# Expert tiles of a mixture-of-experts stage: loop of groups with ten expert numbers at a time, against 40 tiles written out with one number each and three tiles in flight

## The chip, the core and the metric

The kernel runs on one core of a Trainium2 chip. The metric is the device time of one launch in microseconds (us). The kernel before took 883.25 us, the median of 3 runs (881.26 to 885.95). The profile is of one further execution.

## The reference

Two layers over 8 sequences of 512 tokens with 128 features, all float32. Layer 0 has causal attention with low-rank scores and then a feed-forward part of 8 experts; layer 1 has a time mixing (a scan over the tokens) and a small inner network. The change touches only the experts of layer 0:

```python
normed = _layernorm(hidden_states, ln_w, ln_b)
xf = normed.reshape(-1, h)                       # 4096 tokens of 128
top_idx = jnp.argmax(xf @ router_w, axis=-1)     # one of 8 experts for each token
top_score = jax.nn.sigmoid(jnp.max(logits, axis=-1))
def body(acc, ew):
    g, u, d, e = ew
    w = jnp.where(top_idx == e, top_score, 0.0)[:, None]
    xe = xf * w
    hmid = jax.nn.silu(xe @ g) * (xe @ u)
    return (acc + hmid @ d, None)
shared = jax.nn.silu(xf @ sh_gate) * (xf @ sh_up) @ sh_down
moe_out = (routed + shared).reshape(b, s, h)
```

## The kernel before

The program is a chain of blocks: attention, then `moe`, then `mixing`. Each block is written by hand as one instruction stream per engine, with semaphores between them, and a block ends when all engines have arrived (the barrier stands at L1088).

`moe` norms the tokens, computes the router's logits, and sorts the tokens by expert: every token gets a row in `sorted_in` (in device memory), such that each tile of 128 rows belongs to a single expert. With 32 blocks of tokens and 8 experts there are 40 tiles (`TILES`). GpSimd scatters the rows by 32 indirect DMAs (L1178), while TensorE computes the shared expert. The number of the expert of each tile lies in `expert_i`, a row of 40 integers in SBUF.

Then come the 40 tiles, the part that is changed. For tile t:

- SyncE loads its rows into `tin` (8 buffers, L1115) and stores each pair of results to `sorted_out` (L1109);
- TensorE turns them (`turn_in`, L1260) and ScalarE scales them into `tn` (`n_of`, L1377);
- TensorE multiplies by the gate and up weights of the tile's expert, 512 columns wide (`up`, two matmuls, L1267). The weight is addressed by a register that holds the expert's number;
- ScalarE takes the tanh (`tanh_of`, L1384) and VectorE makes the hidden values in two steps (`hidden`, L1522 and L1527);
- TensorE turns them (`turn_hidden`, two matmuls, L1275), ScalarE copies them into `thT` (`hidden_of`, L1391), and TensorE multiplies by the down weights of the expert (`down`, four matmuls, L1285), which are addressed by the same register;
- VectorE copies the result into `tout` (`output`, L1536).

TensorE's order within step t is turn_in(t+2), up(t+1), turn_hidden(t), down(t-1). `tn`, `tth`, `tsil`, `thid` and the banks `TIN` and `TGU` have two buffers each, so up(t+1) is the last large piece between up(t) and turn_hidden(t), which needs what ScalarE and VectorE make of up(t). The 40 steps are five groups of eight (`GROUP`): the first and the last group are written out, the three between them are a loop on each engine (`Fori`). At the start of each group TensorE's sequencer executes one load instruction (L1292) which fetches 9 or 10 expert numbers from `expert_i` into registers; one more such load, of one number, stands ahead of the first up. The sequencer is in order: what stands behind the load in TensorE's stream is issued after it.

Of the kernel before, what the change touches and what calls it, by code (L numbers as in the profile page):

```python
# [953 lines left out]
def moe(nc, sb, sem, ps, xT, ident, neghalf, mod, col, a, shg_w, shu_w, shd_w, router_w,  # L954
# [10 lines left out]
    ZT = 10  # L965

# [45 lines left out]
    tn = [sb(f"tn{p}", [D, P]) for p in range(2)]  # L1012
    tth = [sb(f"tth{p}", [P, HID]) for p in range(2)]
    tsil = [sb(f"tsil{p}", [P, HID]) for p in range(2)]
    thid = [sb(f"thid{p}", [P, HID]) for p in range(2)]
# [7 lines left out]
    TIN, TGU = [ps[:, 5, 0:P], ps[:, 6, 0:P]], [ps[:, 0, :], ps[:, 1, :]]  # L1023
    THT, TY = [ps[:, 2, 0:HID], ps[:, 3, 0:HID]], [ps[:, 4, 0:D], ps[:, 7, 0:D]]
# [53 lines left out]
    def tile_steps(eng, step):  # L1078

        for k in range(GROUP):  # L1080
            step(k, k, 0)
        with eng.Fori(1, TILES // GROUP - 1) as i:
            for k in range(GROUP):
                step(GROUP * i + k, k, i)
        for k in range(GROUP):
            step(TILES - GROUP + k, k, TILES // GROUP - 1)

    with nc.Block() as block:  # L1088
        @block.sync
        def _(sp):  # L1090
            for dst, src in ((gu_w[:, :, 0:HID], a["L0_ffn_gate_w"].rearrange("e p f -> p e f")),
                             (gu_w[:, :, HID:], a["L0_ffn_up_w"].rearrange("e p f -> p e f")),
                             (down_w[:, :, :, :], a["L0_ffn_down_w"].rearrange("e (c p) f -> p e c f", p=P))):
                sp.dma_start(dst, src).then_inc(weights_loaded, 16)

            sp.wait_ge(zero_ready, 1)
            for z in range(TILES // ZT):
                sp.dma_start(sorted_in[z * ZT * P:(z + 1) * ZT * P, :].rearrange("(p n) f -> p n f", p=P),
                             zeros[:]).then_inc(zeroed, 16)

            def store(t, k):

                half = (k // 2) % 2
                wait_apart(sp, t_out, t + 2, passed)
                if isinstance(t, int):
                    dst = sorted_out[t * P:(t + 2) * P, :]
                else:
                    dst = sorted_out[bass.ds(t * P, 2 * P), :]
                sp.dma_start(dst.rearrange("(n p) f -> p n f", p=P), tout[half][:]).then_inc(t_stored[half], 16)  # L1109

            def step(t, k):
                if late(t, GROUP):
                    wait_apart(sp, t_hid, t - GROUP + 1, passed)
                src = sorted_in[t * P:(t + 1) * P, :] if isinstance(t, int) else sorted_in[bass.ds(t * P, P), :]
                sp.dma_start(tin[k][:], src).then_inc(t_loaded[k], 16)  # L1115
                if k % 2 and late(t, GROUP + 1):
                    store(t - GROUP - 1, k - 1)

            sp.wait_ge(scattered, 16 * BLOCKS)
            for t in range(GROUP):  # L1120
                step(t, t)
            with sp.Fori(1, TILES // GROUP) as i:
                for k in range(GROUP):
                    step(GROUP * i + k, k)
            for t in range(TILES - GROUP, TILES, 2):
                store(t, t % GROUP)
            for half in range(2):
                sp.wait_ge(t_stored[half], 16 * (TILES // 4))
# [53 lines left out]
        def _(pe):  # L1182
# [71 lines left out]
            def turn_in(t, k):  # L1254
                two = k % 2
                if isinstance(t, int):
                    pe.wait_ge(t_loaded[k], 16 * (t // GROUP + 1))
                if late(t, 2):
                    pe.wait_ge(t_n, t - 1)
                pe.transpose(TIN[two], tin[k][:, 0:D], ident[:]).then_inc(t_in, 1)  # L1260

            def up(t, k, e):
                pe.wait_ge(t_n, t + 1)
                if late(t, 2):
                    pe.wait_ge(t_hid, t - 1)
                w = gu_w[:, one(e), :].rearrange("p o f -> p (o f)")
                pe.matmul(TGU[k % 2], tn[k % 2][:], w, start=True, stop=True).then_inc(t_gu, 1)  # L1267

            def turn_hidden(t, k):
                two = k % 2  # L1270
                pe.wait_ge(t_hid, t + 1)
                if late(t, 2):
                    pe.wait_ge(t_hT, t - 1)
                for c in range(HC):
                    last = pe.transpose(THT[two][:, cols(c)], thid[two][:, cols(c)], ident[:])  # L1275
                last.then_inc(t_turned, 1)

            def down(t, k, e):
                two = k % 2
                pe.wait_ge(t_hT, t + 1)  # L1280
                if late(t, 2):
# [6 lines left out]
            expert_regs = [pe.alloc_register(f"expert{j}") for j in range(GROUP + 2)]  # L1288

            def load_experts(t0, n):  # L1290

                pe.reg_load(expert_regs[:n], expert_i[0:1, t0:t0 + n] if isinstance(t0, int)  # L1292
                            else expert_i[0:1, bass.ds(t0, n)])
                return [pe.snap(r, min_val=0, max_val=E - 1) for r in expert_regs[:n]]

            pe.wait_ge(weights_loaded, 48)
            pe.wait_ge(route, EXPERTS_READY)
            pe.wait_ge(shared_added, B)
            turn_in(0, 0)
            turn_in(1, 1)  # L1300
            up(0, 0, load_experts(0, 1)[0])

            def group(i, first_group, last_group):

                t = GROUP * i
                lo = 0 if first_group else -1
                experts = load_experts(t + lo, GROUP + (0 if last_group else 1) - lo)
                for k in range(GROUP):
                    if not (last_group and k >= GROUP - 2):
                        n = (k + 2) % GROUP  # L1310
                        if not isinstance(t, int):
                            pe.wait_ge(t_loaded[n], 16 * (i + 1 + (k + 2) // GROUP))
                        turn_in(t + k + 2, n)
                    if not (last_group and k == GROUP - 1):
                        up(t + k + 1, (k + 1) % GROUP, experts[k + 1 - lo])
                    turn_hidden(t + k, k)
                    if not (first_group and k == 0):
                        down(t + k - 1, (k - 1) % GROUP, experts[k - 1 - lo])
                if last_group:
                    down(t + GROUP - 1, GROUP - 1, experts[GROUP - 1 - lo])  # L1320

            group(0, True, False)
            with pe.Fori(1, TILES // GROUP - 1) as i:
                group(i, False, False)
            group(TILES // GROUP - 1, False, True)

        @block.scalar
        def _(act):
# [43 lines left out]
            def n_of(t, k):  # L1372
                two = k % 2
                act.wait_ge(t_in, t + 1)
                if late(t, 2):
                    act.wait_ge(t_gu, t - 1)
                act.activation(tn[two][:], TIN[two], ACT.Identity, bias=col("ln_b"), scale=col("ln_w")).then_inc(t_n, 1)  # L1377

            def tanh_of(t, k):
                two = k % 2  # L1380
                act.wait_ge(t_gu, t + 1)
                if late(t, 2):
                    act.wait_ge(t_sil, t - 1)
                act.activation(tth[two][:], TGU[two][:, 0:HID], ACT.Tanh, scale=tin[k][:, D:D + 1]).then_inc(t_th, 1)  # L1384

            def hidden_of(t, k):
                two = k % 2
                act.wait_ge(t_turned, t + 1)
                if late(t, 2):
# [3 lines left out]
            def tile(t, k, i):  # L1393
                if not (isinstance(t, int) and t + 2 >= TILES):
                    n_of(t + 2, (k + 2) % GROUP)
                if not (isinstance(t, int) and t + 1 >= TILES):
                    tanh_of(t + 1, (k + 1) % GROUP)
                hidden_of(t, k)

            n_of(0, 0)  # L1400
            n_of(1, 1)
            tanh_of(0, 0)
            tile_steps(act, tile)

        @block.vector
        def _(dve):
# [112 lines left out]
            def hidden(t, k):  # L1519
                two = k % 2  # L1520
                dve.wait_ge(t_th, t + 1)
                dve.scalar_tensor_tensor(tsil[two][:], tth[two][:], 1.0, TGU[two][:, 0:HID], ALU.add,  # L1522
                                         ALU.mult).then_inc(t_sil, 1)
                dve.wait_ge(t_sil, t + 1)
                if late(t, 2):
                    dve.wait_ge(t_turned, t - 1)
                dve.scalar_tensor_tensor(thid[two][:], tsil[two][:], tin[k][:, D + 1:D + 2], TGU[two][:, HID:],  # L1527
                                         ALU.mult, ALU.mult).then_inc(t_hid, 1)

            def output(t, k, i):  # L1530
                half, two = (k // 2) % 2, k % 2
                dve.wait_ge(t_down, t + 1)
                if two == 0 and late(t, 4):

                    dve.wait_ge(t_stored[half], 16 * (GROUP // 4 * i + k // 4))
                dve.tensor_copy(tout[half][:, two, :], TY[two]).then_inc(t_out, 1)  # L1536

            def tile(t, k, i):
                if not (isinstance(t, int) and t + 1 >= TILES):
                    hidden(t + 1, (k + 1) % GROUP)  # L1540
                if late(t, 1):
                    output(t - 1, (k - 1) % GROUP, i)

            hidden(0, 0)
            tile_steps(dve, tile)
            output(TILES - 1, GROUP - 1, TILES // GROUP - 1)

# [415 lines left out]
```

## Time and profile before

| | |
|---|---|
| median of 3 runs | 883.25 us (881.26 to 885.95) |
| the profiled execution's own time | 883.53 us |
| its span, first to last instruction | 881.8 us |
| TensorE busy | 704.4 us (80%) |
| VectorE, ScalarE, GpSimd busy | 564.0, 426.3, 265.4 us |
| granted TensorE clock, mean | 0.897 |
| the 40 expert tiles, first turn_in to last output | 556.76 to 652.56 us |

In the rows, PE is TensorE's matmuls and PEld its weight loads, DVE is VectorE, ACT ScalarE, POOL GpSimd, SP SyncE. A `q` behind the name means the engine's sequencer (PEldq is TensorE's). A granted clock of 1.00 is 2.4 GHz, 0.50 is 1.2 GHz; a value between them is a mean over a stretch with both. "[idle before <-releaser]" is the time for which the engine had nothing to do and what ended it; "issue" means that it waited for nothing that the profile shows.

### The profile page before, as it was taken

How to read it: one execution, taken by the hardware profiler on the slowest of the kernel's cores; microseconds unless marked ns; L12 is line 12 of the kernel's file. 1: busy time of each engine (PE TensorE's matmuls, PEld its weight loads, DVE VectorE, ACT ScalarE, POOL GpSimd, SP SyncE). 2: the span in 40 equal slices, each digit the busy share in tenths (PEclk: the TensorE clock that was granted, in tenths of full speed). 3: DMA queues.
4: the chain of work that ended last, by engine and by line, in shares of the span. 5: the costliest groups of instructions: out<-in, count | busy, mean ns of one | idle time of the engine just before them, and what ended most of it. 6: DMA issues, size and time to landing. Idle time of an engine off the chain costs nothing. (4 is left out here: it accounts for less than half of the span.)

```text
span 881.8 us, 14380 instructions
## 1 busy us (share of the span) xinstructions
PE 704.4 (80%) x4297; PEld 407.0 (46%) x4328; DVE 564.0 (64%) x1214; ACT 426.3 (48%) x788; POOL 265.4 (30%) x372
## 2 busy tenths in 40 slices
PE   3447999999987999999666689877855577878876
PEld 3224565656554666665356534444532233333332
DVE  4347787877774777772168588444434778888870
ACT  0101667676754666667433222444432236666665
POOL 5403213121210303000154257000014466666440
PEclk9986999999997999999856599998886669999999
DMA  5023231313131222200070011221110000000000
GB/s 111 18 96 108 78 105 59 99 61 102 59 99 36 76 83 79 69 30 2 11 255 1 0 38 53 64 59 50 48 43 12 13 12 24 25 24 21 13 15 24
DMA packets 42605, 47.92 MB, mean 54 GB/s; under 512 B 7008, under 2 KB 35568, under 8 KB 42544
## 3 DMA queue, kind: packets, MB, share of 16 engines
q1 hardware_dynamic: 38000, 42.65, 15.4%
q0 software_dynamic: 2496, 4.42, 1.7%
q8 instruction: 37, 0.61, 0.3%
q10 hardware_dynamic: 2048, 0.05, 0.2%
q14 instruction: 24, 0.20, 0.1%
HBM read 30.83 MB, written 15.88 MB: 53 GB/s over the span
## 5 line engine op out<-in xcount | busy, mean ns | idle before, releaser
L888 DVE TENSOR_REDUCE nmax<-ps 128x4 f32<-128x512 f32 (+2 forms) x192 | 196.4, 1041 | 79.1 <-PE ps L609 40.6
L817 ACT ACTIVATE PR<-ps 128x512 f32<-128x512 f32 x320 | 172.6, 598 | 64.1 <-PE ps L633 41.7
L607 PE MATMUL ps<-Ks,Qs 72*128 72x384 bf16 (+3 forms) x512 | 116.0, 313 | 15.7 <-DMA Ks<-qk_parts 12.4
L629 PE MATMUL ps<-Qs,Ks 75*128 75x512 bf16 (+3 forms) x512 | 111.0, 300 | 9.0 <-issue 7.4
L652 PE MATMUL ps<-PR,Vg 128*32 128x512 f32 (+3 forms) x1024 | 77.7, 445 | 3.6 <-issue 3.6
L1725 PE MATMUL ps<-relu,Wc 128*128 128x512 f32 x128 | 66.8, 628 | 14.3 <-ACT relu L1794 13.7
L609 PE MATMUL ps<-mask,identb 128*128 128x128 bf16 (+1 forms) x322 | 77.3, 240 | 0.0
L607 PEld LDWEIGHTS ps<-Ks,Qs 72*128 72x128 bf16 x512 | 45.3, 101 | 51.2 <-issue 24.5
L1656 POOL DMA_INDIRECT back<-sorted_out,pos_i x32 | 33.7, 1054 | 110.6 <-POOLq L1088 102.1
L629 PEld LDWEIGHTS ps<-Qs,Ks 75*128 75x128 bf16 x512 | 45.0, 98 | 28.2 <-issue 9.0
L652 PEld LDWEIGHTS ps<-PR,Vg 128*32 128x32 f32 x1024 | 31.0, 111 | 47.0 <-issue 41.8
L1267 PE MATMUL ps<-gu_w,tn 128*128 x80 | 49.2, 701 | 0.6 <-ACT tn L1377 0.4
L1794 ACT ACTIVATE relu<-s_mlp,b1p,w1p 128x512 f32<-128x512 f32 x64 | 49.0, 805 | 0.0
L1522 DVE SCALAR_TENSOR_TENSOR tsil<-tth,ps 128x256 f32<-128x256 f32 x40 | 16.9, 421 | 50.0 <-ACT tth L1384 50.0
L1786 ACT ACTIVATE xnt<-ps,nmean_t,rstd_t 128x128 f32<-128x128 f32 x64 | 24.1, 456 | 49.8 <-POOL nmean_t L1675 49.8
L796 ACT ACTIVATE yT<-ps 128x512 f32<-128x512 f32 x32 | 19.1, 597 | 54.0 <-PE ps L652 54.0
L574 POOL COPY Vg<-V 128x128 f32<-128x128 f32 x32 | 9.3, 290 | 115.4 <-PE ps L652 115.4
L1725 PEld LDWEIGHTS ps<-relu,Wc 128*128 128x128 f32 x128 | 21.0, 191 | 43.0 <-ACT relu L1794 34.9
L609 PEld LDWEIGHTS ps<-mask,identb 128*128 128x128 bf16 x352 | 35.7, 101 | 9.0 <-issue 7.0
L1178 POOL DMA_INDIRECT sorted_in<-rows,pos_i x32 | 31.3, 979 | 22.4 <-DVE later L1493 13.0
L533 POOL TENSOR_SCALAR rstd_a<-mv_a 128x4 f32<-128x4 f32 x8 | 1.8, 229 | 118.3 <-DVE mv_a L858 118.3
L560 POOL CAST part<-full 128x512 bf16<-128x512 f32 x16 | 9.8, 612 | 84.3 <-ACT full L784 84.3
(268 smaller groups left out, 1431.0 us busy)
## 6 DMA issues: line engine op xcount, KB each, us to landing
Qs<-qk_parts SPq DMA_DIRECT2D x96, 96.0 KB
Ks<-qk_parts SPq DMA_DIRECT2D x96, 96.0 KB
qk_parts<-part SPq DMA_DIRECT2D x16, 384.0 KB, 3.2
sorted_in<-zeros_m SPq DMA_DIRECT2D x4, 660.0 KB, 8.3
tin<-sorted_in SPq DMA_DIRECT2D x40, 66.0 KB, 1.8
sorted_out<-tout SPq DMA_DIRECT2D x20, 128.0 KB, 1.8
x_in<-in_L_attn_x_dram SPq DMA_DIRECT2D x8, 256.0 KB, 2.7
out_dram<-y_out SPq DMA_DIRECT2D x8, 256.0 KB, 2.3
```

Of the source, the lines that this page charges most:

```text
L607: pe.matmul(banks[:, k, j, :], Qs[par][0:STACK, h, ib * P:(ib + 1) * P], Ks[par][0:STACK, h, 0:n], start=(j == 0), stop=False, skip_group_ ...
L609: last = pe.matmul(banks[:, k, :, n - P:n], identb[:], mask4[:, 0:per, :], start=False, stop=True, skip_group_check=True)
L629: pe.matmul(bank[:, at:at + T - jb * P], Ks[par][0:MAX_ROW + NPART, h, jb * P:(jb + 1) * P], Qs[par][0:MAX_ROW + NPART, h, jb * P:T], star ...
L652: last = pe.matmul(Y[32 * hh:32 * hh + 32, jb * P:T], Vg[odd][:, jb, hh, :], PR[odd][:, hh, at:at + n], start=(jb == 0), stop=(jb == NB - ...
L817: act.activation(dst, src, ACT.Exp).then_inc(exp_done, 1)
L888: dve.tensor_reduce(dst, banks, AX_X, ALU.max, negate=True).then_inc(max_taken, 1)
L1178: pool.indirect_dma_start(sorted_in, bass.IndirectOffsetOnAxis(pos_i[:, n:n + 1], 0), rows[:, n, :], None).then_inc(scattered, 16)
L1267: pe.matmul(TGU[k % 2], tn[k % 2][:], w, start=True, stop=True).then_inc(t_gu, 1)
L1656: pool.indirect_dma_start(back[b % 2][:, n, :], None, sorted_out, bass.IndirectOffsetOnAxis(pos_i[:, NB * b + n:NB * b + n + 1], 0)).then_ ...
L1725: pe.matmul(O2, Wc[:, p, :], r[p % RR][:], start=(p == 0), stop=(p == HP - 1)).then_inc(relu_used, 1)
L1786: last = act.activation(xn[k][:, n, :], NORM_IN[k][:, n * P:(n + 1) * P], ACT.Identity, bias=nmean[k][:, n:n + 1], scale=rstd[k][:, n:n + 1])
L1794: act.activation(r[p % RR][:], units[:], ACT.Relu, bias=b1p[:, p:p + 1], scale=w1p[:, p:p + 1]).then_inc(relu_ready, 1)
```

## The change

- The loop over groups is gone on every engine: all 40 tiles are written out, with constants in the waits and addresses.
- TensorE's sequencer loads one expert number per tile, 40 load instructions of one number each, into 40 registers. The load for tile t+3 stands behind up(t+2).
- Three tiles are in flight (`AHEAD = 3`): TensorE's step is turn_in(t+3), up(t+2), turn_hidden(t), down(t-1); ScalarE's is n_of(t+3), tanh_of(t+2), hidden_of(t); VectorE's is hidden(t+2), output(t-1). `tn`, `tth`, `tsil`, `thid` and the bank `TGU` have three buffers; `TIN` has one instead of two, so that turn_in(t) waits for n_of(t-1).
- SyncE's order of loads and stores stays as it was, written out.

The core of the diff, for TensorE:

```diff
-    TIN, TGU = [ps[:, 5, 0:P], ps[:, 6, 0:P]], [ps[:, 0, :], ps[:, 1, :]]
-    THT, TY = [ps[:, 2, 0:HID], ps[:, 3, 0:HID]], [ps[:, 4, 0:D], ps[:, 7, 0:D]]
+    TGU = [ps[:, 0, :], ps[:, 1, :], ps[:, 2, :]]
+    TIN = ps[:, 3, 0:P]
+    THT, TY = [ps[:, 4, 0:HID], ps[:, 5, 0:HID]], [ps[:, 6, 0:D], ps[:, 7, 0:D]]
...
+            def turn_in(t):
+                pe.wait_ge(t_loaded[t % GROUP], 16 * (t // GROUP + 1))
+                if t >= 1:
+                    pe.wait_ge(t_n, t)
+                pe.transpose(TIN, tin[t % GROUP][:, 0:D], ident[:]).then_inc(t_in, 1)
+
+            def up(t, e):
                 pe.wait_ge(t_n, t + 1)
-                if late(t, 2):
-                    pe.wait_ge(t_hid, t - 1)
+                if t >= AHEAD:
+                    pe.wait_ge(t_hid, t - AHEAD + 1)
...
-            expert_regs = [pe.alloc_register(f"expert{j}") for j in range(GROUP + 2)]
-
-            def load_experts(t0, n):
-
-                pe.reg_load(expert_regs[:n], expert_i[0:1, t0:t0 + n] if isinstance(t0, int)
-                            else expert_i[0:1, bass.ds(t0, n)])
-                return [pe.snap(r, min_val=0, max_val=E - 1) for r in expert_regs[:n]]
...
-            group(0, True, False)
-            with pe.Fori(1, TILES // GROUP - 1) as i:
-                group(i, False, False)
-            group(TILES // GROUP - 1, False, True)
+            def load_expert(t):
+                r = pe.alloc_register(f"expert{t}")
+                pe.reg_load([r], expert_i[0:1, t:t + 1])
+                experts.append(pe.snap(r, min_val=0, max_val=E - 1))
+
+            load_expert(0)
             pe.wait_ge(shared_added, B)
+            for t in range(AHEAD):
+                turn_in(t)
+                if t:
+                    up(t - 1, experts[t - 1])
+                    load_expert(t)
+            for t in range(TILES + 1):
+                if t + 3 < TILES:
+                    turn_in(t + 3)
+                if t + 2 < TILES:
+                    up(t + 2, experts[t + 2])
+                if t + 3 < TILES:
+                    load_expert(t + 3)
+                if t < TILES:
+                    turn_hidden(t)
+                if t >= 1:
+                    down(t - 1, experts[t - 1])
```

## Rows read from the trace of the kernel before

**Rows 1.** The page: span, TensorE busy, its granted clock in 40 slices.
```profile
span 881.8 us, 14380 instructions
...
PE 704.4 (80%) x4297; PEld 407.0 (46%) x4328; DVE 564.0 (64%) x1214; ACT 426.3 (48%) x788; POOL 265.4 (30%) x372
...
PEclk9986999999997999999856599998886669999999
```

**Rows 2.** The page's groups: busy, mean ns, idle before; the next block's first work.
```profile
L1656 POOL DMA_INDIRECT back<-sorted_out,pos_i x32 | 33.7, 1054 | 110.6 <-POOLq L1088 102.1
```

**Rows 3.** Stretches of four tiles (length, busy by engine, PEclk, DMA share, GB/s).
```profile
572.36:584.35 11.99, 9.08 (x39) 5.38 (x37) 4.61 (x13) 5.17 (x14) 0.00 (x0) 0.86 0.20 54
584.35:591.31 6.96, 6.96 (x38) 4.35 (x37) 4.21 (x12) 4.68 (x13) 0.00 (x0) 1.00 0.24 66
591.31:604.49 13.18, 9.87 (x38) 5.87 (x37) 4.50 (x13) 5.01 (x13) 0.00 (x0) 0.74 0.16 46
604.49:611.40 6.91, 6.91 (x39) 4.36 (x38) 4.32 (x12) 4.69 (x13) 0.00 (x0) 1.00 0.25 67
611.40:624.56 13.16, 10.04 (x39) 6.17 (x38) 4.41 (x12) 4.99 (x14) 0.00 (x0) 0.74 0.17 46
631.59:642.91 11.32, 8.89 (x38) 5.48 (x37) 4.52 (x13) 5.03 (x14) 0.00 (x0) 0.85 0.16 43
```

**Rows 4.** TensorE's waits in the tile stage: us in total, times, longest.
```profile
PE ps L1260 <- issue: 11.6, 4, 3.3
```

**Rows 5.** The register loads by line (ns min/median/max, first and last start).
```profile
L1292 PEldq TENSOR_LOAD <-expert_i x6: 501/2476/2660, 557.1 to 633.2; - x6
...
L1292 PEldq TENSOR_LOAD <-expert_i x1: 501/501/501, 557.1 to 557.1; - x1
...
L1292 PEldq TENSOR_LOAD <-expert_i x1: 867/867/867, 557.9 to 557.9; - x1
...
L1292 PEldq TENSOR_LOAD <-expert_i x1: 2371/2371/2371, 633.2 to 633.2; - x1
```

**Rows 6.** Timeline of TensorE, start and us: stage begin, and second group boundary's tiles.
```profile
557.89 2.07 PE L1267 MATMUL ps<-gu_w,tn 128*128 x2 [0.43 <-ACT tn L1377]
559.76 0.42 PE L1260 MATMUL ps<-ident,tin 128*128 128x128 f32 x1
...
596.53 0.47 PE L1260 MATMUL ps<-ident,tin 128*128 128x128 f32 x1 [3.31 <-issue]
...
600.00 0.42 PE L1260 MATMUL ps<-ident,tin 128*128 128x128 f32 x1
```

**Rows 7.** Timeline of all engines, two tiles at full clock.
```profile
586.20 1.02 PE L1267 MATMUL ps<-gu_w,tn 128*128 x2
...
587.13 0.20 PEld L1275 LDWEIGHTS ps<-ident,thid 128*128 128x128 f32 x2 [0.73 <-DVE thid L1527]
...
587.26 0.47 ACT L1384 ACTIVATE tth<-ps,tin 128x256 f32<-128x256 f32 x1 [0.40 <-PE ps L1267]
...
587.88 0.27 PE L1260 MATMUL ps<-ident,tin 128*128 128x128 f32 x1
...
588.23 0.48 DVE L1527 SCALAR_TENSOR_TENSOR thid<-tsil,tin,ps 128x256 f32<-128x256 f32 x1
...
588.76 0.25 PEld L1275 LDWEIGHTS ps<-ident,thid 128*128 128x128 f32 x2 [0.56 <-DVE thid L1527]
...
589.53 0.27 PE L1260 MATMUL ps<-ident,tin 128*128 128x128 f32 x1
```

**Rows 8.** TensorE's sequencer ahead of a slow up, and that up.
```profile
L1282 PEldq EVENT_SEMAPHORE  x1: 51/51/51, 580.4 to 580.4; - x1
...
L1273 PEldq EVENT_SEMAPHORE  x1: 51/51/51, 581.2 to 581.2; - x1
...
580.18 1.79 PE L1267 MATMUL ps<-gu_w,tn 128*128 x2
```

**Rows 9.** The tile loads: KB each, us from issue to landing.
```profile
tin<-sorted_in SPq DMA_DIRECT2D x40, 66.0 KB, 1.8
```

More of the change, by code:

```diff
@@ L965, in moe @@
     ZT = 10
+    AHEAD = 3
     sorted_in = nc.dram_tensor("sorted_in", (TILES * P, ROW), F32, kind="Internal").ap()
@@ L1011, in moe @@
     tin = [sb(f"tin{k}", [P, ROW]) for k in range(GROUP)]
[L1012 to L1015, printed above, removed]
+    tn = [sb(f"tn{p}", [D, P]) for p in range(AHEAD)]
+    tth = [sb(f"tth{p}", [P, HID]) for p in range(AHEAD)]
+    tsil = [sb(f"tsil{p}", [P, HID]) for p in range(AHEAD)]
+    thid = [sb(f"thid{p}", [P, HID]) for p in range(AHEAD)]
     thT = [sb(f"thT{p}", [P, HC, P]) for p in range(2)]
@@ L1076, in shared_steps @@
         step(B, 0, False, True)
[L1078 to L1086, printed above, removed]
     with nc.Block() as block:
@@ L1099, in _, with store @@
                              zeros[:]).then_inc(zeroed, 16)
[L1101 to L1117, printed above, removed]
-            sp.wait_ge(scattered, 16 * BLOCKS)
[L1120 to L1124, printed above, removed]
+            def store(t):
+                half = (t // 2) % 2
+                sp.wait_ge(t_out, t + 2)
+                sp.dma_start(sorted_out[t * P:(t + 2) * P, :].rearrange("(n p) f -> p n f", p=P),
+                             tout[half][:]).then_inc(t_stored[half], 16)
+            sp.wait_ge(scattered, 16 * BLOCKS)
+            for t in range(TILES):
+                if t >= GROUP:
+                    sp.wait_ge(t_hid, t - GROUP + 1)
+                sp.dma_start(tin[t % GROUP][:], sorted_in[t * P:(t + 1) * P, :]).then_inc(t_loaded[t % GROUP], 16)
+                if t % 2 and t >= GROUP + 1:
+                    store(t - GROUP - 1)
             for t in range(TILES - GROUP, TILES, 2):
-                store(t, t % GROUP)
+                store(t)
             for half in range(2):
@@ L1251, in _, with turn_hidden, down @@
             shared_steps(pe, shared)
[L1254 to L1257, printed above, removed]
-                if late(t, 2):
-                    pe.wait_ge(t_n, t - 1)
-                pe.transpose(TIN[two], tin[k][:, 0:D], ident[:]).then_inc(t_in, 1)
-            def up(t, k, e):
+            def turn_in(t):
[4 more added lines that the diff above has]
+            def up(t, e):
                 pe.wait_ge(t_n, t + 1)
-                if late(t, 2):
-                    pe.wait_ge(t_hid, t - 1)
+                if t >= AHEAD:
+                    pe.wait_ge(t_hid, t - AHEAD + 1)
                 w = gu_w[:, one(e), :].rearrange("p o f -> p (o f)")
-                pe.matmul(TGU[k % 2], tn[k % 2][:], w, start=True, stop=True).then_inc(t_gu, 1)
-            def turn_hidden(t, k):
-                two = k % 2
+                pe.matmul(TGU[t % AHEAD], tn[t % AHEAD][:], w, start=True, stop=True).then_inc(t_gu, 1)
+            def turn_hidden(t):
+                two = t % 2
                 pe.wait_ge(t_hid, t + 1)
-                if late(t, 2):
+                if t >= 2:
                     pe.wait_ge(t_hT, t - 1)
                 for c in range(HC):
-                    last = pe.transpose(THT[two][:, cols(c)], thid[two][:, cols(c)], ident[:])
+                    last = pe.transpose(THT[two][:, cols(c)], thid[t % AHEAD][:, cols(c)], ident[:])
                 last.then_inc(t_turned, 1)
-            def down(t, k, e):
-                two = k % 2
+            def down(t, e):
+                two = t % 2
                 pe.wait_ge(t_hT, t + 1)
-                if late(t, 2):
+                if t >= 2:
                     pe.wait_ge(t_out, t - 1)
@@ L1299, in _ @@
[L1299 to L1320, printed above, removed]
@@ L1322, in _ @@
-            group(0, True, False)
-            with pe.Fori(1, TILES // GROUP - 1) as i:
-                group(i, False, False)
-            group(TILES // GROUP - 1, False, True)
+            experts = []
+            def load_expert(t):
[3 more added lines that the diff above has]
+            load_expert(0)
+            pe.wait_ge(shared_added, B)
+            for t in range(AHEAD):
[3 more added lines that the diff above has]
+                    load_expert(t)
@@ L1369, in _, with n_of, tanh_of, hidden_of @@
             shared_steps(act, shared)
-            def n_of(t, k):
-                two = k % 2
+            def n_of(t):
                 act.wait_ge(t_in, t + 1)
[L1375 to L1380, printed above, removed]
-                act.wait_ge(t_gu, t + 1)
[L1382 to L1387, printed above, removed]
+                if t >= AHEAD:
+                    act.wait_ge(t_gu, t - AHEAD + 1)
+                act.activation(tn[t % AHEAD][:], TIN, ACT.Identity, bias=col("ln_b"),
+                               scale=col("ln_w")).then_inc(t_n, 1)
+            def tanh_of(t):
+                act.wait_ge(t_gu, t + 1)
+                if t >= AHEAD:
+                    act.wait_ge(t_sil, t - AHEAD + 1)
+                act.activation(tth[t % AHEAD][:], TGU[t % AHEAD][:, 0:HID], ACT.Tanh,
+                               scale=tin[t % GROUP][:, D:D + 1]).then_inc(t_th, 1)
+            def hidden_of(t):
+                two = t % 2
                 act.wait_ge(t_turned, t + 1)
-                if late(t, 2):
+                if t >= 2:
                     act.wait_ge(t_down, t - 1)
                 act.activation(thT[two][:].rearrange("p c n -> p (c n)"), THT[two], ACT.Copy).then_inc(t_hT, 1)
[L1393 to L1403, printed above, removed]
+            n_of(0)
+            n_of(1)
+            tanh_of(0)
+            n_of(2)
+            tanh_of(1)
+            for t in range(TILES):
+                if t + 3 < TILES:
+                    n_of(t + 3)
+                if t + 2 < TILES:
+                    tanh_of(t + 2)
+                hidden_of(t)
         @block.vector
@@ L1516, in _, with hidden, output @@
             shared_steps(dve, shared)
-            def hidden(t, k):
-                two = k % 2
+            def hidden(t):
+                own = t % AHEAD
                 dve.wait_ge(t_th, t + 1)
-                dve.scalar_tensor_tensor(tsil[two][:], tth[two][:], 1.0, TGU[two][:, 0:HID], ALU.add,
+                dve.scalar_tensor_tensor(tsil[own][:], tth[own][:], 1.0, TGU[own][:, 0:HID], ALU.add,
                                          ALU.mult).then_inc(t_sil, 1)
                 dve.wait_ge(t_sil, t + 1)
-                if late(t, 2):
-                    dve.wait_ge(t_turned, t - 1)
-                dve.scalar_tensor_tensor(thid[two][:], tsil[two][:], tin[k][:, D + 1:D + 2], TGU[two][:, HID:],
+                if t >= AHEAD:
+                    dve.wait_ge(t_turned, t - AHEAD + 1)
+                dve.scalar_tensor_tensor(thid[own][:], tsil[own][:], tin[t % GROUP][:, D + 1:D + 2], TGU[own][:, HID:],
                                          ALU.mult, ALU.mult).then_inc(t_hid, 1)
-            def output(t, k, i):
-                half, two = (k // 2) % 2, k % 2
+            def output(t):
+                half, two = (t // 2) % 2, t % 2
                 dve.wait_ge(t_down, t + 1)
-                if two == 0 and late(t, 4):
-                    dve.wait_ge(t_stored[half], 16 * (GROUP // 4 * i + k // 4))
+                if two == 0 and t >= 4:
+                    dve.wait_ge(t_stored[half], 16 * (t // 4))
                 dve.tensor_copy(tout[half][:, two, :], TY[two]).then_inc(t_out, 1)
[L1538 to L1546, printed above, removed]
+            hidden(0)
+            hidden(1)
+            for t in range(TILES + 1):
+                if t + 2 < TILES:
+                    hidden(t + 2)
+                if t >= 1:
+                    output(t - 1)
 def mixing(nc, out, sb, sem, ps, xT, ident, neghalf, mod0, mod, col, Wmix, WoR, Win2, Wc, w1p, b1p, gcst, pos_i,
```

## The prediction

> **What bounds the kernel now.** I read the page first, for how much of the span each engine works and where TensorE's clock falls. TensorE is busy for 80% of the span, more than any other engine, and its granted clock sags in several slices; four of them lie in the stage of the 40 expert tiles, three quarters of the way through [rows 1]. The groups of the page then say whether time saved in this stage reaches the end: the first work of the next block, GpSimd's gather at L1656, waited 102.1 us for the barrier of this block and for nothing else [rows 2]. So the end of the tile stage sets when everything behind it starts, and a microsecond taken out of it is a microsecond of the span. The stage runs from 556.76 to 652.56, 95.8 us for 40 tiles, 2.4 us each.
>
> Next the stretches of four tiles. Two kinds alternate. Inside a group four tiles take 6.96 and 6.91 us, 1.735 us each, with TensorE busy all the time at a granted clock of 1.00. Across a group boundary four tiles take 11.99, 13.18, 13.16 and 11.32 us, and the clock is 0.74 to 0.86 [rows 3]. The waits name what begins each of these: TensorE stood idle for 11.6 us in 4 pieces, the longest 3.3, until "issue", at the first turn_in of a group [rows 4]. The register loads fill exactly this place. The four of the later groups lie around the median 2476 ns, up to 2660 [rows 5]: TensorE's sequencer is in order, so nothing behind the load is issued. After the pause the tiles are slow: from 596.53 to 600.00 one takes 3.47 us [rows 6] instead of 1.735, because the pause took the clock down to 1.2 GHz for some microseconds.
>
> **Inside a group** the bound is mixed. In the timeline, up(t) is followed by its weight load of turn_hidden only when VectorE's thid is there: the load waited 0.73 and 0.56 us for it, and the matmul behind the second of them starts close to the end of up. The periods between turn_ins alternate accordingly: 587.88 to 589.53 is 1.65 us, where TensorE's own work sets the pace, and the ones with a visible wait take up to 1.79 [rows 7]. TensorE's work for a tile by itself is therefore 1.64 us.
>
> **Part 1: the five group loads go.** What they cost, pause and slow tiles together, is the four boundary stretches less sixteen ordinary tiles: 11.99 + 13.18 + 13.16 + 11.32 = 49.65 us, less 16 x 1.735 = 27.8, gives 21.9 us [rows 3]. The fifth, at the start of the first group, took 0.87 us and ran beside up(0) [rows 5, 6]; it is worth nothing.
>
> **Part 2: forty loads of one number come.** The trace has one load of a single number: 0.50 us [rows 5]. The price in the middle of the stage isn't in the trace and has to be bounded. Below: nine numbers once took 867 ns, so a number may cost as little as 0.1 us. Above: nine numbers took 2371 ns at the last group, 2.7 times as much as at the first. If that is a price of the place and not of the count, one number could cost 2.4 us. Between them I take 0.50, for it is the only row of the same size, and the other rows lie on a line with it: from 1 number (501) to 9 (2371) is 234 ns each, and one number more brings it to about 2.6 us, where the three loads of ten lie. The odd one is the 867. I keep both ends for the range.
>
> The Trainium skill ("Runtime: NRT & Kernel Launch", Instruction fetch mechanics) puts a register load at about 200 ns per register, bulk loads included; the slope of 234 ns agrees with it, and by it a single load stays small.
>
> Then: is a load of 0.50 us seen at all? It stands behind up(t+2), the longest piece of TensorE's work (0.85 us of the 1.64 by the start of the next piece, 587.13 less 586.20 less the wait). What counts is how far the sequencer runs ahead. In a slow tile it passed the wait of a down at 580.4 and that of the next turn_hidden at 581.2, having issued four downs, a turn_in and two ups in between, all while the up of 580.18 was running [rows 8]. So issuing a tile costs the sequencer about 0.8 us, and it may be most of a tile ahead. With the load and the move behind it (0.1 us, estimated) a tile needs 0.8 + 0.5 + 0.1 = 1.4 us of sequencer, under TensorE's 1.64. The cover is thus 0.75 us deep: a load up to about that costs nothing, and each 0.1 us above it costs 0.1 us a tile, 4 us in all. The first group's load shows such cover at work: up(0) starts at 557.89, a load of 0.87 us starts at 557.9, and the next turn_in starts at 559.76, when up(0) has left the array [rows 5, 6]. Priced at nothing, and if the cover is gone at 0.5 us a tile.
>
> The Trainium skill has a rule that speaks against this part: "DMA: Bandwidth & Descriptors" (Latency and other measured facts) gives a floor of about 600 ns to such a load, which the compiler spreads over several values. The 501 ns row lies under that floor. By the page 40 floors are 24 us, an estimate, and would eat the gain if none of it were covered; that case is a rival below, worked from the row.
>
> **Part 3: three tiles in flight.** turn_hidden(t) now has up(t+1) and up(t+2) ahead of it, so the chain up, tanh, tsil, thid (587.26 to 588.71 in rows 7) gets a whole tile more. The wait for thid goes, and the period falls from 1.735 to 1.64: some 35 full-speed tiles by 0.095 is 3.3 us. What could be late next: ScalarE, busy 4.68 us in four tiles of 6.96, 1.17 a tile, and VectorE with 1.05 [rows 3]; both under 1.64. TIN has a single bank: turn_in(t+4) waits for n_of(t+3), whose turn_in came one period earlier and which needs, ScalarE's queue included, about 1 us. Covered. Queued behind a late turn_in would be up, the load, turn_hidden and down, so it would be felt. Tile loads land in 1.8 us [rows 9] with SyncE five tiles or more ahead; covered. At the fill one up more stands before the first turn_hidden, at the end one tile less is left behind the last up. I take it as nothing, within 1.5 us.
>
> **Sum.** 21.9 + 3.3 = 25.2 us off. The profiled execution took 883.53 us, 0.28 above the median of the runs, so the two may be used alike: 883.5 - 25.2 = 858.3, say 858. Its own range is 853 to 864.
>
> **Rivals.** (A) The loads are seen: each of about 38 in the steady part adds its 0.50 and a move, 0.54 us, because waits keep the sequencer from running ahead. For it: turn_hidden must be issued after the load, and up before it waits for n_of. Against: the cover of 0.87 us at up(0). 38 x 0.54 = 20.5 us, so 858.3 + 20.5 = 879.
>
> (B) The other side: the price is of the place, about 2.4 us whatever the count. For it: nine numbers at 867 ns in one place and 2371 in another. Against: the single one at 501 and the line through the other sizes. Then a tile takes the sequencer 0.8 + 2.4 + 0.1 = 3.3 us, TensorE is idle half of it, and falls to 1.2 GHz, where its own work needs 3.47 us [rows 6]. With 3.4 us for 37 tiles and 7 for the ends the stage takes 133 us, 37 more than the 95.8: 920 us. It loses gain from 0.75 us a load on, and it is slower than before from 2.4 - 0.9 = 1.5 us on.
>
> (C) The single TIN bank or ScalarE's order costs 0.2 us a tile: 40 x 0.2 = 8 us, 866. For it, the buffer that is lost; against, the busy times above.
>
> **Chances.** Forecast 0.70, C 0.08, A 0.10, B 0.12. What a measurement of this kernel can tell from no change is about 0.5%, 4.4 us. A at 879 lies on that border, so I split it: faster 0.82, same 0.06, slower 0.12. The range is 852 to 878: it leaves out B and half of A at the top, and a little below the forecast's own range.
>
> **What would show it.** Part 1: no idle of 3 us before turn_in, and a granted clock of 1.00 from the first microseconds of the stage to its end. Part 2: 40 TENSOR_LOADs of about 0.5 us and no "issue" idle on TensorE behind up. Part 3: turn_in to turn_in at 1.64 us, no weight load of turn_hidden that waits for thid, and a stage of 70 to 71 us. A TENSOR_LOAD of 1 us or more, or a clock below 1.00 in the middle of the stage, would prove me wrong.

## The result, and the profile after

The changed kernel takes 855.26 us in the median of 4 runs (854.77 to 859.07), against 883.1 for the kernel before: a ratio of 0.969 (95% interval 0.965 to 0.973), 27.8 us less. Forecast were 858 and 25 less. The profiled execution took 855.57 us.

The page's head answers to [rows 1]:

```profile
span 853.4 us, 14188 instructions
...
PE 693.2 (81%) x4327; PEld 405.3 (47%) x4327; DVE 562.7 (66%) x1214; ACT 426.0 (50%) x788; POOL 266.0 (31%) x372
...
PEclk9997799999998999999985559999976779999999
```

The stage runs from 555.57 to 625.05 us, 69.5 us where it was 95.8. The windows of its stretches (columns as in [rows 3]) show no pause any more behind the start. The first 5.83 us run at a mean clock of 0.71 (0.70 in the kernel before); after them it is 1.00 throughout. 8 tiles from 574.67 take 13.08 us, 1.635 each:

```profile
555.57:561.40 5.83, 5.18 (x12) 2.35 (x13) 1.34 (x4) 2.58 (x7) 0.00 (x0) 0.71 0.35 79
...
574.67:587.75 13.08, 13.08 (x74) 8.87 (x73) 8.82 (x24) 9.65 (x26) 0.00 (x0) 1.00 0.33 87
587.75:618.82 31.07, 31.07 (x173) 21.06 (x172) 20.95 (x57) 22.93 (x59) 0.00 (x0) 1.00 0.31 77
```

In TensorE's timeline, which answers to [rows 7], no piece has an idle time before it (the middle of the stage is shown):

```profile
580.55 0.38 PE L1254 MATMUL ps<-ident,thid 128*128 128x128 f32 x2
580.77 0.61 PE L1264 MATMUL ps<-down_w,thT 128*128 x4
581.22 0.27 PE L1239 MATMUL ps<-ident,tin 128*128 128x128 f32 x1
581.32 1.02 PE L1246 MATMUL ps<-gu_w,tn 128*128 x2
582.18 0.38 PE L1254 MATMUL ps<-ident,thid 128*128 128x128 f32 x2
...
582.85 0.27 PE L1239 MATMUL ps<-ident,tin 128*128 128x128 f32 x1
```

The loads by line, which answer to [rows 5], and the only wait of turn_hidden's weight load for thid that is left (it had 21.4 us in 32 pieces before, read from the trace of before in the same view):

```profile
L1273 PEldq TENSOR_LOAD <-expert_i x40: 295/300/500, 550.9 to 618.3; - x40
```

```profile
PEld ps L1254 <- DVE thid L1495: 0.2, 1, 0.2
```

The two spans differ by 28.4 us: 26.3 in the stage, 1.2 ahead of it (556.76 less 555.57) and 0.8 behind it (229.2 less 228.4). The last two are not the change's: over the traces of kernels with the same code ahead, the stage began anywhere from 552.8 to 558.0 us.

### The profile page after: what moved, and what is told of

The parts are those of the page before. It is cut to its first block and busy times, and to the rows that moved or that the text cites. A ratio compares the mean times of both kernels' runs of the same rounds, so it can differ in the third digit from the quotient of the medians.

```text
span 853.4 us, 14188 instructions
## 1 busy us (share of the span) xinstructions
PE 693.2 (81%) x4327; PEld 405.3 (47%) x4327; DVE 562.7 (66%) x1214; ACT 426.0 (50%) x788; POOL 266.0 (31%) x372
## 5 line engine op out<-in xcount | busy, mean ns | idle before, releaser
L607 PE MATMUL ps<-Ks,Qs 72*128 72x384 bf16 (+3 forms) x512 | 119.2, 319 | 13.5 <-DMA Ks<-qk_parts 12.2
L609 PE MATMUL ps<-mask,identb 128*128 128x128 bf16 (+2 forms) x352 | 90.6, 257 | 0.0
L1246 PE MATMUL ps<-gu_w,tn 128*128 x80 | 42.6, 616 | 0.0
L639 PE MATMUL ps<-maskT,identb 128*128 128x256 bf16 x128 | 35.4, 276 | 0.0
```

What stands on the lines that cost most here:

```text
L607: pe.matmul(banks[:, k, j, :], Qs[par][0:STACK, h, ib * P:(ib + 1) * P], Ks[par][0:STACK, h, 0:n], start=(j == 0), stop=False, skip_group_ ...
L609: last = pe.matmul(banks[:, k, :, n - P:n], identb[:], mask4[:, 0:per, :], start=False, stop=True, skip_group_check=True)
L639: last = pe.matmul(bank.rearrange("p (k n) -> p k n", k=4)[:, 0:4:3, :], identb[:], maskT[:], start=False, stop=True, skip_group_check=True)
L1246: pe.matmul(TGU[t % AHEAD], tn[t % AHEAD][:], w, start=True, stop=True).then_inc(t_gu, 1)
```

## Experiments

All kernels but two start from the changed one. "Period" is turn_in to turn_in in TensorE's timeline, "stage" the time from the first turn_in to the end of the last output, in one profiled execution. The first expectation calls the changed kernel's stage 68.9 us, because it ends it 0.6 us earlier, at 624.44. In the edits, `...` marks lines that are left out.

**Two tiles in flight.**

```diff
-    AHEAD = 3
+    AHEAD = 2
...
-                if t + 3 < TILES:
-                    turn_in(t + 3)
-                if t + 2 < TILES:
-                    up(t + 2, experts[t + 2])
...
+                if t + AHEAD < TILES:
+                    turn_in(t + AHEAD)
+                if t + AHEAD - 1 < TILES:
+                    up(t + AHEAD - 1, experts[t + AHEAD - 1])
...
```

ScalarE's and VectorE's orders are shifted by one tile likewise.

> The changed kernel, written out and with one number per load, but with two tiles in flight instead of three. Theory (the pauses of the group loads and the slow clock behind them were the large part, the wait for thid the small one): turn_in to turn_in goes from 1.635 back to about 1.73 us, the clock stays at 1.00, the stage is about 4 us longer than the changed kernel's 68.9, time 859 to 860. Rival (it is the third tile that covers the loads): with two in flight the load of 0.30 us is seen in every tile, 0.3 to 0.4 x 40 = 12 to 16 us, time 867 to 871.

860.07 us (859.71 to 862.08), stage 73.3. Periods alternate between 1.63 and 1.78, mean 1.71, at a clock of 1.00. The wait for thid is back, once a tile. In the kernel before it was:

```profile
PEld ps L1275 <- DVE thid L1527: 21.4, 32, 1.2
```

and here:

```profile
PEld ps L1254 <- DVE thid L1493: 27.1, 40, 1.2
```

The third tile is worth 73.3 - 69.5 = 3.8 us (forecast 3.3), and it is not what hides the loads: the rival, 12 to 16 us, falls.

**The loop kept, loads of one number.**

```diff
-                experts = load_experts(t + lo, GROUP + (0 if last_group else 1) - lo)
+                experts = load_experts(t + lo, 2 - lo)
...
                         up(t + k + 1, (k + 1) % GROUP, experts[k + 1 - lo])
+                    if k < GROUP - (2 if last_group else 1):
+                        r, at = expert_regs[k + 2 - lo], t + k + 2
+                        pe.reg_load([r], expert_i[0:1, at:at + 1] if isinstance(t, int)
+                                    else expert_i[0:1, bass.ds(at, 1)])
+                        experts.append(pe.snap(r, min_val=0, max_val=E - 1))
```

> The kernel before, its loop and two tiles in flight kept; only the load of ten numbers at a group's start becomes a load of three, and each further number is loaded by itself behind the up that stands before its own. Theory (the loop itself costs nothing): a load of three takes 0.3 + 2 x 0.26 = 0.8 us, a pause under 1 us at four boundaries, no fall of the clock, time 859 to 863. Rival (the loop's branch, register arithmetic or re-fetched instructions were part of the pause): pauses of 1.5 us or more remain at the boundaries behind a branch, with slow tiles after some of them, 868 or more.

866.56 us (864.1 to 869.02), stage 80.5: above the theory's range, below the rival's. Of the stage's 95.8 us, 15.3 went with the shape of the loads alone, and the clock stayed at 1.00 over the boundaries:

```profile
588.00:594.00 6.00, 4.70 (x24) 2.80 (x23) 2.57 (x8) 2.69 (x8) 0.00 (x0) 1.00 0.31 85
604.50:611.00 6.50, 5.17 (x25) 2.83 (x24) 3.14 (x9) 3.42 (x9) 0.00 (x0) 1.00 0.22 60
```

The period over a boundary is 2.78 to 3.28 us and the one behind it up to 2.1. The loads of three took 0.82 to 1.00 us, more than the 0.8 expected. Between the last register operation of the tile and the load 0.30 to 0.62 us pass, in which the sequencer executes the loop's arithmetic, a branch (0.22 and 0.23 us where it is taken) and an address. The last step, 80.5 - 73.3 = 7.2 us, is therefore mixed. The four loads of three last 3.7 us in sum; the other 3.5 are put down to the loop by subtraction, and no run separates the two.

**No loads.** The expert of a tile is a constant, its lookup is left out.

```diff
-                r = pe.alloc_register(f"expert{t}")
-                pe.reg_load([r], expert_i[0:1, t:t + 1])
-                experts.append(pe.snap(r, min_val=0, max_val=E - 1))
+                experts.append(t // 5)
```

> The changed kernel without any load of expert numbers: tile t takes the weights of expert t // 5, a constant, so the lookup of the tile's expert is left out. Theory (40 loads are covered completely): 855, the same as the changed kernel within 1 us, turn_in to turn_in still 1.635 us. Rival (they are covered in part, 0.1 us a tile is seen): 851.

855.76 us (853.66 to 858.63), stage 69.2 against 69.5, period 1.635 in both. The forty loads cost nothing in the steady part.

**Loads of eight.**

```diff
+                if t % GROUP:
+                    return
+                regs = [pe.alloc_register(f"expert{t + j}") for j in range(GROUP)]
+                pe.reg_load(regs, expert_i[0:1, t:t + GROUP])
...
```

> The changed kernel, written out and with three tiles in flight, but the numbers come in five loads of eight, one ahead of every eighth tile. Theory (price by the count: 0.3 us and 0.26 for each further number, 2.1 us; the sequencer is about 1 us ahead of TensorE): four pauses of about 1 us each on TensorE, too short for the clock to fall, 859 to 861. Rival 1 (three tiles in flight cover a bulk load): 855. Rival 2 (a pause of 1 us is enough for the clock to fall): four times 1 + 2.5 us, 869.

856.2 us (853.72 to 856.58), stage 69.4. The time is that of rival 1, but for another reason: the loads themselves are cheap (the first of the program took 0.79 us, the others 0.59 to 0.60).

```profile
L1275 PEldq TENSOR_LOAD <-expert_i x5: 590/596/786, 552.0 to 608.0; - x5
```

Eight numbers in 0.59 us, where ten had taken 2.6 and nine 2.37 or 0.87 [rows 5]. Neither the count nor the place in the stage explains that. What differs is the number at which the load starts, and the kernel around it. The next two runs separate these.

**Ten from an odd start, three in flight.**

```diff
+                lo, hi = max(t - 1, 0), min(t + GROUP + 1, TILES)
+                pe.reg_load(extra[:t - lo] + regs + extra[1:1 + hi - t - GROUP], expert_i[0:1, lo:hi])
```

> The changed kernel (written out, three tiles in flight) with the kernel before's shape of load: ten numbers from the one before a group's first on (7, 15, 23; nine from 31), the surplus ones into spare registers. In the run before this one eight numbers from 8, 16, 24 and 32 on took 0.59 us; in the kernel before ten from 7 on took 2.6. Theory (the start decides the price, an odd start costs 0.24 us for each number): the four loads take 2.4 to 2.6 us again; the sequencer is about 1 us ahead, so TensorE pauses about 1.5 us four times, short enough for the clock to stay: 860 to 862. If the clock falls as in the kernel before: 865 to 870. Rival (what made them slow was the loop, or two tiles in flight, and not the start): 0.6 to 0.9 us a load and 856.

862.27 us (859.62 to 865.97), stage 75.4. The loads take 2.41 to 2.43 us (nine: 2.17), near the 2.58 to 2.66 (nine: 2.37) of the kernel before; the four periods with one are 3.11, 3.12, 3.17 and 3.00. TensorE's timeline and the clock over the first:

```profile
565.57 1.02 PE L1246 MATMUL ps<-gu_w,tn 128*128 x2
567.80 0.41 PE L1254 MATMUL ps<-ident,thid 128*128 128x128 f32 x2 [1.20 <-issue]
```

```profile
561.00:578.00 17.00, 15.80 (x86) 10.35 (x85) 10.71 (x30) 11.38 (x29) 0.00 (x0) 1.00 0.25 64
```

Loads of the same shape cost 21.9 us in the kernel before (by [rows 3]), of which TensorE was idle for 11.6 [rows 4]. The other 10 were nearly all tiles at a low clock, as behind the third of its pauses:

```profile
616.40:622.00 5.60, 5.54 (x13) 3.12 (x14) 1.10 (x3) 1.77 (x4) 0.00 (x0) 0.50 0.04 14
```

Here they cost 75.4 - 69.5 = 5.9: four pauses of 1.1 to 1.3 us (4.8 in sum), and no slow tiles behind them, for the clock stayed at 1.00. Two things changed together, the shorter pause and the clock: of the 16 us between 21.9 and 5.9, some 7 are idle time and some 9 slow tiles.

**The loop with loads from a multiple of eight.**

```diff
+                    pieces = [(-1, 1), (0, GROUP)] + ([] if last_group else [(GROUP, 1)])
+                    for off, n in pieces:
+                        s = t + off
+                        pe.reg_load(expert_regs[off + 1:off + 1 + n], expert_i[0:1, s:s + n] if isinstance(t, int)
+                                    else expert_i[0:1, bass.ds(s, n)])
```

> The kernel before, loop and two tiles in flight kept; each later group's load of ten numbers is split into one (the tile before the group), eight (the group's own, starting at a multiple of eight) and one (the tile after it). Theory (start decides): 0.3 + 0.6 + 0.3 = 1.2 us of loads instead of 2.6, pauses of about 1.6 us, no fall of the clock, 866 to 869. Rival (the count decides): 2.4 us or more in sum, the clock falls, 880 or more.

869.64 us (868.03 to 872.05), just above the theory's range, stage 83.0. TensorE pauses for up to 2.23 us at a boundary, and the clock stays at 1.00:

```profile
593.91 0.32 PE L1260 MATMUL ps<-ident,tin 128*128 128x128 f32 x1 [2.23 <-issue]
```

```profile
590.00:597.00 7.00, 4.78 (x22) 2.44 (x21) 3.05 (x9) 2.90 (x8) 0.00 (x0) 1.00 0.19 48
```

The same ten numbers, in three loads of about 0.31, 0.75 and 0.31 us instead of one of 2.6, take 12.8 us off the old stage; the rival that the count decides falls. Eight numbers took 0.74 to 0.88 in this kernel and 0.59 in the written-out one. That is open; the loop's addresses are not the reason, for the 0.88 is the last group's, whose address is a constant.

Nor do the registers explain the dear loads. In the kernel before nine numbers go into the same nine registers twice: from 0 on in 867 ns, from 31 on in 2371 [rows 5].

**Shapes of loads.** A list of sixteen further loads behind the last down showed nothing: the trace holds forty loads and none of the sixteen, whose registers nobody reads.

> The changed kernel with sixteen more loads behind the last down, for their durations alone: (first number, count) = (0,1) (1,1) (0,2) (1,2) (0,4) (1,4) (0,8) (1,8) (2,8) (4,8) (8,8) (0,9) (8,9) (31,9) (7,10) (8,10). Theory (start decides): 0.30 for one number wherever it lies; eight from 0 or 8 in 0.6, nine from 0 or 8 in 0.87, ten from 8 near 1.1; from 1, 7 and 31 about 0.24 for each number, 2.0 to 2.6. Rival (stage decides): here, with TensorE idle, all loads of a count cost the same.

It took 856.09 us. So the shapes went into the stage itself:

```diff
+                n = dict([(0, 2), (2, 2), (4, 1), (5, 2), (7, 1), (8, 4), (12, 4), (16, 2), (18, 4), (22, 1), (23, 1), (24, 8), (32, 1), (33, 4), (37, 3)]).get(t)
+                if n is None:
+                    return
+                regs = [pe.alloc_register(f"expert{t + j}") for j in range(n)]
+                pe.reg_load(regs, expert_i[0:1, t:t + n])
...
```

The second kernel has the list of its own expectation in this place.

> The changed kernel with the 40 numbers loaded in 15 pieces, each ahead of its first tile: (first number, count) = (0,2) (2,2) (4,1) (5,2) (7,1) (8,4) (12,4) (16,2) (18,4) (22,1) (23,1) (24,8) (32,1) (33,4) (37,3). Theory (an odd start costs 0.24 us a number, an even start little more than one number): (5,2) 0.7, (33,4) 1.2, (37,3) 0.9; (2,2) and (16,2) under 0.4, (8,4) (12,4) (18,4) about 0.4, (24,8) 0.6. Rival (only starts at a multiple of eight are cheap): (2,2) and (18,4) as dear as the odd ones. Time 855 to 857 in both.

> As load_shapes_a, in 8 pieces: (0,4) (4,8) (12,2) (14,8) (22,3) (25,8) (33,1) (34,6). Theory (odd or even start): (4,8) and (14,8) 0.6 as (8,8) had, (34,6) 0.5, (22,3) 0.4, (25,8) 2.1. Rival 1 (multiple of eight): (4,8), (14,8) and (34,6) at 0.24 a number too, 1.5 to 2.1. Rival 2 (what costs is to cross from one block of eight numbers into the next): (14,8) and (4,8) between.

854.67 and 859.58 us, one run each; the second lies above the 855 to 857 expected, and its dear loads show in three periods of 2.61, 2.80 and 2.11 us. Of the first, the loads (2,2), (8,4), (16,2), (18,4), (24,8), (33,4):

```profile
L1276 PEldq TENSOR_LOAD <-expert_i x1: 540/540/540, 557.0 to 557.0; - x1
...
L1276 PEldq TENSOR_LOAD <-expert_i x1: 342/342/342, 566.8 to 566.8; - x1
...
L1276 PEldq TENSOR_LOAD <-expert_i x1: 549/549/549, 579.9 to 579.9; - x1
...
L1276 PEldq TENSOR_LOAD <-expert_i x1: 1010/1010/1010, 583.2 to 583.2; - x1
...
L1276 PEldq TENSOR_LOAD <-expert_i x1: 592/592/592, 593.0 to 593.0; - x1
...
L1276 PEldq TENSOR_LOAD <-expert_i x1: 1147/1147/1147, 607.7 to 607.7; - x1
```

Of the second, (4,8), (14,8), (25,8), (34,6):

```profile
L1276 PEldq TENSOR_LOAD <-expert_i x1: 611/611/611, 562.0 to 562.0; - x1
...
L1276 PEldq TENSOR_LOAD <-expert_i x1: 1937/1937/1937, 577.8 to 577.8; - x1
...
L1276 PEldq TENSOR_LOAD <-expert_i x1: 2088/2088/2088, 596.8 to 596.8; - x1
...
L1276 PEldq TENSOR_LOAD <-expert_i x1: 1469/1469/1469, 612.6 to 612.6; - x1
```

Theory and all rivals fall. Even starts (18, 14, 34) are about as dear as odd ones, and a start at 4 is as cheap as one at 8. One rule fits the rows: from a multiple of four the load takes four numbers at a time, 0.34 us for the first four and about 0.26 for the next, and what is left over one by one; from any other start it takes all one by one, 0.3 us for the first and about 0.24 for each further one. (2,2) and (16,2) hold fewer than four, so each is two single ones, 0.54 and 0.55. (14,8): 0.3 + 7 x 0.234 = 1.94. The rule also explains the odd row of [rows 5]: nine from 0 are two fours and a single, 0.34 + 2 x 0.26 = 0.86 (measured 0.867).

The rule is read from durations; the trace doesn't show the single fetches. It isn't exact: (33,4) and (25,8) took 0.13 and 0.11 us more than it gives, the tens of the kernel before up to 0.2 more, the loads of three in the loop up to 0.2 more, and the eights of the loop 0.1 to 0.3 more.

**More loads in each tile.**

```diff
...
+                for j in range(2):
+                    r = ring[j][t % 5]
+                    pe.reg_load([r], expert_i[0:1, t:t + 1])
+                    now.append(pe.snap(r, min_val=0, max_val=E - 1))
...
```

The second kernel has `range(3)`.

> The changed kernel with a second load of the same number for each tile, into a register of its own, which addresses the down weights. Each load and move is about 0.34 us of sequencer. By the prediction's budget (0.8 us to issue a tile, so 0.75 us of cover) 0.68 us is still hidden: turn_in to turn_in 1.635 us, 855. Rival, read from the changed kernel's trace: there the sequencer works 1.4 us of each 1.635, load included, so 0.34 more makes 1.74 and the period follows: about 4 us more, 859.

> The same with three loads for each tile (up, first half of down, second half of down), 1.02 us of sequencer. By the prediction's budget (0.8 + 1.02 = 1.82 us) the period grows by 0.19, 7 us in all, 862. By the sequencer's work as the changed kernel's trace shows it (1.4 + 0.68 = 2.08 us) it grows by 0.45, 17 us in all, 872.

863.37 us (861.66 to 866.04), stage 77.6; and 879.58 us (874.87 to 882.08), stage 91.4. Both lie above both forecasts. With three, the sequencer is the bound: the period is 2.25 in the mean (2.19 to 2.36), and TensorE waits for the sequencer in nearly every tile:

```profile
PE ps L1254 <- issue: 11.7, 35, 0.5
```

```profile
591.25 0.27 PE L1239 MATMUL ps<-ident,tin 128*128 128x128 f32 x1
...
592.75 0.41 PE L1254 MATMUL ps<-ident,thid 128*128 128x128 f32 x2 [0.35 <-issue]
...
593.52 0.27 PE L1239 MATMUL ps<-ident,tin 128*128 128x128 f32 x1
```

In this trace the loads of one tile start at 591.30, 591.75 and 592.19, and the first of the next tile at 593.56. So a load of 0.30 us with its move and the gaps occupies the sequencer for 0.45, not 0.34. Three are 1.34, and 2.26 - 1.34 = 0.92 us is what issuing the rest of this tile takes. The fastest tiles say 0.85: a period of 2.19 with three loads, of 1.75 with two (0.90 us of loads). So 1.635 less 0.85 to 0.92, or 0.72 to 0.79 us a tile, are free for loads.

Two loads need 0.11 to 0.18 us more than that, over 37 tiles 4.3 to 6.7 us. Fourteen of the 80 loads took 0.38 to 0.61 us instead of 0.30, which adds up to 2.9 us; why they did is open. The sum, 7.2 to 9.6 us, fits the 8.1 by which the stage grew.

**Warm start.**

```diff
             pe.wait_ge(shared_added, B)
+            for _ in range(20):
+                pe.transpose(TGU[2][:, 0:P], ident[:], ident[:])
             for t in range(AHEAD):
```

> The changed kernel with 20 turns of the identity into an unused bank ahead of turn_in(0), in the 2.9 us in which TensorE waits for the first tile. Theory (the first tiles run at 1.2 GHz only because TensorE stood idle before them): the granted clock stays at 1.00 and the stage gets 1.5 to 2.5 us shorter, 853. Rival (the pause is too short to matter, the clock falls for what follows, the waits of the fill): the stretch stays at 0.7 and the time at 855.

854.75 us (851.98 to 857.89, 6 runs), ratio to the kernel before 0.968 (0.965 to 0.971): by time not to be told from the changed kernel. The stage is 67.9 instead of 69.5 us and the first five turn_ins come within 4.46 us instead of 5.83, at full clock:

```profile
558.95:563.41 4.46, 3.78 (x14) 1.71 (x13) 1.66 (x4) 2.57 (x7) 0.00 (x0) 1.00 0.36 89
```

The theory holds in the trace: TensorE ran at a low clock there because it had stood idle. The gain in time isn't shown; 1.6 us is less than the 5 us by which the start of the stage varies.

## Why the prediction was right

**The bound.** Right: 26.3 of the 28.4 us of span were the stage's, and what lies behind moved with it. One reading of the page was off: three slices of the clock below 9 lie in the stage (the 28th to the 30th), not four, and the lowest ones, at 5 and 6, lie outside it. Nothing in the sum hangs on that.

**The size.** 27.8 us came off where 25.2 were forecast. Of the 28.4 us of span, 26.3 are the stage's, 1.1 more than the sum. The other 2.0 lie ahead of the stage and behind it and have nothing to do with the change; that part is luck.

**Part 1, the group loads, 21.9 us.** Shown in two steps: 95.8 to 80.5 with the loop kept, 80.5 to 73.3 written out, 22.5 us together. The prediction put it all on the load. Part of the second step's 7.2 us, some 3.5 by subtraction, belongs to the loop's branches and address arithmetic, which the prediction did not name. That the clock was part of the price, as forecast, is seen in the kernel before itself (0.50 behind a pause) and in the odd-start run, where the same loads left the clock at 1.00 and cost 5.9.

**Part 2, forty single loads, 0.** Right in size, shown by the run without loads. The numbers under it were off.

- The load takes 0.30, not 0.50. The 501 ns row was the first load of the program, and the first one takes 0.2 to 0.3 us more in every trace that has loads (500 against 300 here).
- The straight line through 501, 2371 and 2.6 us was no general price but that of a start off a multiple of four. The 867 that I called odd was the regular one of the other kind.
- The cover was too generous. Issuing a tile takes 0.85 to 0.92 us, not 0.8. The 0.8 was read from the wait of a down to the wait of the next turn_hidden [rows 8], which leaves out issuing the turn_hidden itself (its wait at 592.6, the next down's at 592.8, in the trace with three loads). So 0.72 to 0.79 us are free, of which the move and the gaps beside a load take 0.15. By this estimate a single load could be 0.57 to 0.64 us long, not 0.75, before it costs anything; the 0.50 that I reckoned with would have fitted, and 0.30 does easily.
- The 0.85 us for up doesn't come out of the rows named for it (587.13 less 586.20 is 0.93, less the wait of 0.73 is 0.20). The timeline after gives 0.86, from 581.32 to 582.18.
- The load does not run beside up(t+2), as I wrote, but ahead of it: the sequencer executes it at 580.7, while the down matmuls run, and up(t+2) starts at 581.32.

The Trainium skill's floor of about 600 ns for such a load ("DMA: Bandwidth & Descriptors", Latency and other measured facts) does not hold here: in the changed kernel all loads but the first lie at 0.30 to 0.31 us, and the first at 0.50. Its 200 ns per register, bulk included ("Runtime: NRT & Kernel Launch", Instruction fetch mechanics), fits starts off a multiple of four (0.24), not the others (about 0.07 for each of four); the page speaks of registers that the runtime loads, and here the kernel loads them from SBUF.

**Part 3, the third tile, 3.3.** Measured 3.8, at the period of 1.635 that was read as TensorE's own work. TIN's single bank is seen once, 0.64 us at the second turn_in, where nothing covers it.

**The signs.** Two did not come as written. The loads took 0.30 instead of about 0.5 us, and the clock was not at 1.00 from the first microseconds of the stage but 0.71 over the first 5.83, as before the change; TensorE waits 2.88 us for the first tile there, and the warm start shows that this is the reason. The stage is 69.5 us, just under the 70 to 71 forecast.

**Rivals.** A (loads seen) and B (2.4 us whatever the count) were wrong as mechanisms, but prices near B's exist: 1.94 and 2.09 us for eight numbers from 14 and 25 on, 2.41 for ten from 7. C fell with the constant period. Two small slips stand in the working: A's 0.54 has 0.04 us for the move that Part 2 put at 0.1, and half of A's chance on each side gives faster 0.83 and same 0.05. A and B become real where loads, moves and gaps take more than 0.72 to 0.79 us a tile; two and three single loads show it.

## What to carry to other kernels

A pause of the sequencer is paid twice where TensorE's clock falls behind it: price the slow tiles too (here 10 us beside 11.6 of idle). A pause that is cut short enough is paid once, as the odd-start run shows. A bulk load of registers was cheap here from a multiple of four on and dear from elsewhere, so align it or load single numbers. The budget for such instructions is the period less the sequencer's other work, which shows once enough of them are added to make the sequencer the bound.

## What was unexpected in the hardware

- Registers loaded from SBUF come four at a time only from a multiple of four numbers: 8 in 0.59 to 0.61 us from 4 or 8, 1.94 from 14, 2.09 from 25.
- The first single load of the program takes 0.50 us, later ones 0.30 (with two loads a tile some took up to 0.61).
- TensorE kept 2.4 GHz over pauses of 1.1 to 1.3 us every eight tiles, and in loop_even_start over three pauses of 2.1 to 2.2 us. In the kernel before it was idle for 2.4 to 3.3 us at the four boundaries and fell to 1.2 GHz at each of them, for 3 to 7 us. All of this is from one profiled execution of each kernel.
